# A graph kernel: attribute split moved and double-buffered, destination one-hots moved to ScalarE, two rows opened early at each step of layer 1

## The chip, the cores and the metric

The kernel runs on one core of one Trainium2 chip. The metric is the device time of one launch in microseconds (us). Before the change the median of three runs is 2406.2 us (2404.22 to 2410.39). The profiled execution took 2411.98 us, with a span of 2410.1 us from its first to its last instruction.

## What is computed

A two-layer graph network on 6250 nodes with 48 features and 206250 edges, sorted by destination. Layer 0 computes one gated message per edge and sums the messages by source node. Layer 1 runs five propagation steps over the same graph. Cut to the core:

```python
# layer 0, h = relu(layernorm(x))
gate = silu(edge_attr @ W1.T + b1) @ W2.T + b2            # 40 attributes per edge
gate = gate + sum(emb[z[src]] * (emb[z[dst]] @ adaptW.T))
msg  = gate * h[dst] * (cutoff(distance) * mult[dst])
agg  = segment_sum(msg, src) / segment_sum(mult[dst], src)
x    = x + layernorm(h + agg) * gamma + beta
# layer 1, h = relu(layernorm(x)); row, col = edges and one loop per node
w = dinv[row] * dinv[col]
for _ in range(5):
    h = 0.2 * segment_sum(w * h[row], col) + 0.8 * h0     # h0 is the h before the loop
x = x + h
```

## The kernel before

**Tiling.** Nodes are 49 tiles of 128 (TILES). Edges are padded to 1616 chunks of 128. Sixteen chunks make one of 101 pairs (PAIRS), the unit in which layer 0 processes edges.

**Stage A, the long middle of the launch.** Two jobs run interleaved. The first job counts, for each pair of node tiles, how many edges go from one node to another, and writes this count matrix to memory (counts_d, 8-bit); layer 1 multiplies by it. It runs in 25 blocks of eight turns. In a turn (function turn of each engine) VectorE makes the one-hot tiles hot_tile, hot_low and twice hot_mult (lines 1101 to 1107); TensorE makes 16 products into counts for one half, 16 into ps_tot, and 16 into counts for the other half (lines 952, 958); ScalarE copies each half out of counts (line 888), and TensorE may start the second half only when the first is copied (c_took). After turn 7 SyncE waits until ScalarE has copied all of the block, stores it with two DMAs (line 804), waits until they have landed (line 807), and only then goes on in its list.

The second job is layer 0's edge work. Its steps are the "points" (i, k) of each engine's function point, k from 0 to 3. A block has the points of five pairs, j = 0 to 4, all of them written between the turns in one fixed order that is the same on every engine (POINTS). With T for a turn and jk for point k of the j-th pair of the block, the order is:

```
T0 00 01 02 | T1 03 10 | T2 11 12 13 | T3 20 21 | T4 22 23 30 | T5 31 32 | T6 33 40 41 | T7 42 43
```

For the index i of a point, the work of the engines is:

- k = 0. VectorE splits the attributes of pair i+4 (lines 1116 and 1120): rest_e = raw minus its upper half, then the lowest part = rest_e minus its upper half. TensorE moves pair i+3 into bank_a (function move, lines 963 to 966), after f_hot, f_fa, f_low. ScalarE copies early values into outrow (line 899).
- k = 1. VectorE makes the place one-hots of pair i+4 (line 1124). ScalarE copies the two upper parts and the facts of pair i+4 into parts (lines 904 to 906). TensorE takes out facts, spreads the destination ids of pair i+2 over all partitions into bank_c (line 1003, signals f_acr), makes ranks, features (line 971, needs hot_dst, signals f_feat) and gates (line 1016, needs hid) of pair i+1.
- k = 2. ScalarE copies bank_a of pair i+3 into chosen (line 911). TensorE makes the hidden layer (line 1024). SyncE waits for f_feat and loads dwin of pair i+3 (line 811). VectorE has nothing.
- k = 3. ScalarE applies Silu (line 916), copies run and early values (lines 919, 923, 924). SyncE waits for f_fa and loads raw of pair i+6 (line 814). VectorE does a chain of small steps (lines 1134 to 1160) that needs TensorE's ranks and gates of the same i, and then hot_dst, the one-hot of the destination ids of pair i+2 (line 1163).

There is one rest_e and there are two buffers each of raw and parts. An engine's list is in order: whatever waits holds all that is behind it on that engine. Blocks 0 to 19 carry the points; blocks 1 to 18 are run two at a time by a hardware loop. Blocks 20 to 24 carry the last points and then the tile points of layer 0, which the change leaves alone.

**Stage B, layer 1.** Each of five steps (it) takes 7 rounds of 7 row blocks. For each row block TensorE makes 49 products (line 1517) of a count tile in ring, an 8-bit ring of seven slots that SyncE refills with 784 KB per slot (line 1426, after d_free), with a tile of u_hl. The seven row blocks of a round go to two PSUM banks, four rows and three rows (PARTS). ScalarE copies the lower half of a finished bank (line 1487), VectorE adds and makes the new 16-bit values of u_hl for the next step (lines 1591 to 1601, ten signals on d_dve in each round). A step begins when all rows of the step before are made (d_u).

Of the kernel before, what the change touches and what calls it, by code (L numbers as in the profile page):

```python
# [8 lines left out]
P = 128  # L9
# [54 lines left out]
def gnn_kernel(nc, x, src, dst, dist, attr_r, attr_t, mult_n, types, w1t, b1, w2e, emb, emb_t, adapt_t, gamma, beta,  # L64
               edge_pairs, dst_rows, dst_heads, dst_rounds, mult_rows, out):
    ctx = ExitStack()
    with ctx:
# [8 lines left out]
        def sem(name):  # L76
            return ctx.enter_context(nc.semaphore(name))

        def tiles(ap):
# [90 lines left out]
        d_free, d_u, d_dve, d_sq, d_ac, d_chk, d_same, d_ok = (  # L170
            sem("d_" + n) for n in ("free", "u", "dve", "sq", "ac", "chk", "same", "ok"))
# [7 lines left out]
        f_rest, f_low, f_fa, f_ev, f_fact = (sem("f_" + n) for n in ("rest", "low", "fa", "ev", "fact"))  # L179
# [340 lines left out]
        with ExitStack() as both:  # L520
# [182 lines left out]
            total = sb("total", [P, 1])  # L703
            w1s = sb("w1s", [3 * R, H])
# [28 lines left out]
            rest_e = spare[:, firsts[1]:firsts[2]].rearrange("p (c r) -> p c r", r=R)  # L733
            rest_up = spare[:, firsts[1]:firsts[2]].bitcast(BF).rearrange("p (c r x) -> p c r x", r=R, x=2)[:, :, :, 1]
# [142 lines left out]
            def _(act):  # L877
# [15 lines left out]
                def point(i, b, k):  # L893
# [6 lines left out]
                    if k == 1 and inside(i, 4):  # L900
# [4 lines left out]
                        nc.scalar.activation(parts[:, b, :, R:2 * R], rest_up, ACT.Copy)  # L905
# [32 lines left out]

                act.wait_ge(s_load, 16 * (len(loads) + 5))
# [134 lines left out]
            def _(dve):  # L1074
# [6 lines left out]
                dve.wait_ge(s_load, 16 * (len(loads) + 5))  # L1081
                link(V.tensor_copy(w1x[:, 0, :], w1s[:]))
# [297 lines left out]
        with ExitStack() as st:  # L1380
# [123 lines left out]
            def _(pe):  # L1504
                def with_matrix():
                    for it in range(STEPS):
                        pe.wait_ge(d_u, it + 1)
                        with pe.Fori(0, ROUNDS) as r:
                            n = r + it * ROUNDS
                            for k, (j0, nj) in enumerate(PARTS):  # L1510
                                pe.wait_ge(d_bank[k], n + 1)
                                for j in range(j0, j0 + nj):
                                    wide = 2 * H + (1 if it == 0 else 0)
# [180 lines left out]
```

## Time and profile before

| | value |
|---|---|
| median of three runs | 2406.2 us |
| the profiled execution | 2411.98 us, span 2410.1 us |
| TensorE (PE) busy | 1749.5 us, 73% |
| VectorE (DVE) busy | 1568.3 us, 65% |
| ScalarE (ACT) busy | 833.0 us, 35% |
| GpSimd (POOL) busy | 577.6 us, 24% |
| mean granted TensorE clock | 0.841 of full |

In all views PE is TensorE, PEld its weight loads, DVE VectorE, ACT ScalarE, POOL GpSimd, SP SyncE. Durations of successive instructions of one engine overlap a little, so a sum of durations is more than the time in which the engine was busy. The granted clock has two levels here, 0.50 (1.2 GHz) and 1.00 (2.4 GHz); a mean between them is time at each. A name ending in q stands for an engine's instruction queue, and "issue" for a wait that no recorded event ends. In the trace win names a shared buffer, which holds raw, rest_e, parts and the place one-hots.

### The profile page before, as it was taken

What the parts mean: (1) busy time and instruction counts of PE and PEld (TensorE: products, weight loads), DVE (VectorE), ACT (ScalarE), POOL (GpSimd) and SP (SyncE); (2) the same over time, 40 slices, a digit from 0 to 9 for tenths busy, and PEclk for the clock granted to TensorE, in tenths of its full rate; (3) what the DMA queues carried; (4) which work ended last, traced back from release to release, by engine and by line L of the source; (5) the groups of instructions that cost most, each with busy time, mean ns of one, the idle gap of its engine ahead of it and who ended that gap; (6) DMA issues with size and microseconds to landing.
All of it is one profiled execution on the core that took longest, in us unless ns stands there. A gap on an engine that the chain in (4) does not pass through costs nothing. (4 is left out here: it accounts for less than half of the span.)

```text
span 2410.1 us, 75586 instructions
## 1 busy us (share of the span) xinstructions
PE 1749.5 (73%) x30045; PEld 1529.7 (63%) x30045; DVE 1568.3 (65%) x3183; ACT 833.0 (35%) x1964; POOL 577.6 (24%) x519
## 2 busy tenths in 40 slices
PE   1302288787877878787878876767535999999996
PEld 1300166666666666666666665666535999999996
DVE  4634988787888878788878967878785222222223
ACT  0113165555555555555555643333321000000000
POOL 2872024343434333343334440000000000000000
PEclk9999988888888788788788965565657999999998
DMA  7991022222223222222223213332316999899996
GB/s 217 389 209 44 19 79 93 85 86 91 84 86 113 85 91 92 85 93 85 83 85 93 94 71 114 110 101 91 109 46 246 364 339 375 335 376 342 346 361 206
DMA packets 150818, 386.49 MB, mean 160 GB/s; under 512 B 63773, under 2 KB 65341, under 8 KB 150317
## 3 DMA queue, kind: packets, MB, share of 16 engines
q1 hardware_dynamic: 133716, 345.96, 41.8%
q0 software_dynamic: 16848, 36.97, 4.6%
q8 instruction: 181, 2.97, 0.5%
q14 instruction: 73, 0.60, 0.1%
HBM read 280.67 MB, written 102.19 MB: 159 GB/s over the span
## 5 line engine op out<-in xcount | busy, mean ns | idle before, releaser
L852 POOL DMA_INDIRECT by_tile<-outrow,sidx x404 | 446.7, 1106 | 786.7 <-ACT outrow L899 501.8
L1517 PE MATMUL ps_u<-u_hl,ring 128*128 128x96 f16 (+1 forms) x12005 | 540.3, 208 | 71.2 <-DVEq L1578 57.1
L1517 PEld LDWEIGHTS ps_u<-u_hl,ring 128*128 128x128 fp8e4 x12005 | 538.9, 98 | 72.6 <-issue 72.6
L888 ACT ACTIVATE full<-counts 128x392 fp8e4<-128x392 f32 x800 | 354.3, 495 | 649.1 <-PE counts L952 634.0
L952 PE MATMUL counts<-hot_tile,hot_low 64*128 64x49 f16 x6400 | 276.2, 195 | 270.9 <-DVE hot_mult L1106 229.0
L952 PEld LDWEIGHTS counts<-hot_tile,hot_low 64*128 64x128 f16 x6400 | 231.9, 102 | 363.1 <-issue 208.5
L1103 DVE TENSOR_TENSOR hot_low<-cols,e_low 128x2048 f16<-128x2048 f16 x200 | 243.8, 1219 | 0.0
L958 PE MATMUL ps_tot<-hot_mult,hot_low 128*128 128x98 f16 x3200 | 224.8, 234 | 0.0
L1591 DVE TENSOR_TENSOR t_sb<-ps_u,low_sum 128x192 f32<-128x192 f32 x70 | 23.2, 331 | 294.7 <-ACT low_sum L1487 294.7
L1106 DVE TENSOR_TENSOR hot_mult<-hot_tile,e_mult 128x784 f16<-128x784 f16 x400 | 207.4, 560 | 0.0
L1487 ACT ACTIVATE low_sum<-ps_u 128x192 f32<-128x192 f32 x70 | 21.8, 312 | 533.2 <-PE ps_u L1517 533.2
L958 PEld LDWEIGHTS ps_tot<-hot_mult,hot_low 128*128 128x128 f16 x3200 | 189.6, 112 | 10.1
L965 PEld LDWEIGHTS bank_a<-win 128*126 128x126 bf16 x1616 | 140.1, 166 | 12.1 <-issue 6.7
L965 PE MATMUL bank_a<-win 128*126 128x128 bf16 x1616 | 139.3, 251 | 0.0
L1016 PE MATMUL bank_b<-w2s,hid 49*128 49x48 f32 x808 | 126.5, 303 | 0.0
L1101 DVE TENSOR_TENSOR hot_tile<-cols,e_tile 128x784 f16<-128x784 f16 x200 | 111.9, 559 | 20.0 <-issue 19.4
L1124 DVE TENSOR_TENSOR win<-cols_b,place 128x2048 bf16<-128x2048 bf16 x101 | 123.1, 1219 | 0.0
L1016 PEld LDWEIGHTS bank_b<-w2s,hid 49*128 49x128 f32 x808 | 113.2, 214 | 7.5
L607 PE MATMUL rank<-keep,below 128*128 128x202 f16 x8 | 4.3, 535 | 128.2 <-DVE keep L649 128.2
L1024 PE MATMUL bank_d<-chosen,w1x 120*48 120x512 bf16 x303 | 95.2, 428 | 0.0
L1134 DVE CAST moved<-bank_e 128x12 f16<-128x12 f32 x101 | 16.9, 168 | 116.1 <-PE bank_e L981 116.1
L1116 DVE TENSOR_TENSOR win<-win 128x640 f32<-128x640 f32 x101 | 82.6, 818 | 9.1 <-DMA win<-in_attr_r 7.0
(287 smaller groups left out, 2541.2 us busy)
## 6 DMA issues: line engine op xcount, KB each, us to landing
ring<-counts_d SPq DMA_DIRECT2D x245, 784.0 KB, 5.9
counts_d<-full SPq DMA_DIRECT2D x50, 784.0 KB, 4.8
win<-in_attr_r SPq DMA_DIRECT2D x101, 320.0 KB, 3.1
by_tile<-zrows SPq DMA_DIRECT2D x14, 1848.0 KB, 19.4
win<-by_tile SPq DMA_DIRECT2D x98, 264.0 KB, 2.9
by_tile<-outrow,sidx POOLq DMA_INDIRECT x404
dwin<-by_dst SPq DMA_DIRECT2D x101, 60.0 KB
by_dst<-drow SPq DMA_DIRECT2D x1, 2940.0 KB, 21.0
```

Source lines behind the costliest of these rows:

```text
L852: pool.indirect_dma_start(by_tile[c // 2][:, :], bass.IndirectOffsetOnAxis(ap=sidx[:, b, c:c + 1], axis=0), outrow[:, b, c, :], None).then ...
L888: last = nc.scalar.activation(full[:, slot, h, :, w0:w0 + 8], counts[:, i, 0:8 * TILES].rearrange("p (w t) -> p t w", w=8), ACT.Copy, scal ...
L952: last = nc.tensor.matmul(counts[:, w // 8, (w % 8) * TILES:(w % 8 + 1) * TILES], hot_low[edges, t % 2, w // 2, :, w % 2], hot_tile[edges, ...
L958: nc.tensor.matmul(ps_tot, hot_low[:, t % 2, w // 2, :, w % 2], hot_mult[:, t % 2, w // 2, :, :, w % 2], start=False, stop=False)
L965: nc.tensor.matmul(bank_a[0:WIDE, BANDS[k]:BANDS[k] + ROOM], parts[:, b, k, :], here[:, k // 2, :, k % 2], start=False, stop=False)
L1016: last = nc.tensor.matmul(ps_gate[:, c, :], hid[:, c * P:(c + 1) * P], w2s[:], start=True, stop=True)
L1024: last = nc.tensor.matmul(ps_h[0:H, :], w1x[:, h, :], chosen[0:3 * R, b, :], start=(h == 0), stop=(h == 2))
L1101: V.tensor_tensor(hot_tile[:, t % 2], columns(half, TILES), pairs(e_tile[:, bass.ds(col, WPT)], half, TILES), ALU.is_equal).then_inc(c_key, 1)
L1103: V.tensor_tensor(hot_low[:, t % 2], columns(half, P), pairs(e_low[:, bass.ds(col, WPT)], half, P), ALU.is_equal)
L1106: last = V.tensor_tensor(hot_mult[:, t % 2, :, k], hot_tile[:, t % 2], pairs(e_mult[k][:, bass.ds(col, WPT)], half, TILES), ALU.mult)
L1124: V.tensor_tensor(hot[:, b], cols_b[:].unsqueeze(1).to_broadcast([P, BATCH, ROOM, 2]), pairs(flat[:, bass.ds((i + 4) * (2 * BATCH), 2 * BA ...
L1517: last = nc.tensor.matmul(ps_u[k][:, j - j0, 0:wide], ring[:, j, t * P:(t + 1) * P], u_hl[:, it % 2, t, 0:wide], start=(t == 0), stop=(t = ...
```

## The change

1. The split (new function split) is made at k = 2 instead of k = 0, for pair i+5 instead of i+4, and rest_e has two buffers, of which rest_1 is new. The first pair is split at the first point. SyncE's list stays as it was.
2. hot_dst is no longer made by VectorE. ScalarE makes it at the head of its k = 3: Square of the difference of bank_c and the partition's number into the new tile apart, then Relu of one minus that. Signals are f_apart between the two and f_hott after them.
3. In steps 1 to 4 of layer 1, TensorE makes the first 42 of the 49 products of row block 0, and then of row block 4, before it waits for d_u: their operands are the rows of the first six rounds. The first round of these steps stands outside the loop.
4. A semaphore (d_same) is replaced by a third count on c_sum.

```diff
@@ allocation
+            neg_p = sb("neg_p", [P, 1])
+            apart = sb("apart", [P, 4 * P], BF)
-            rest_e = spare[:, firsts[1]:firsts[2]].rearrange("p (c r) -> p c r", r=R)
+            rest_all = [spare[:, firsts[1]:firsts[2]], sb("rest_1", [P, 2 * BATCH * R])[:]]
+            rest_e = [part.rearrange("p (c r) -> p c r", r=R) for part in rest_all]
@@ scalar, point
-                        nc.scalar.activation(parts[:, b, :, R:2 * R], rest_up, ACT.Copy)
+                        nc.scalar.activation(parts[:, b, :, R:2 * R], rest_up[b], ACT.Copy)
...
                     if k == 3 and inside(i, 2):
+                        act.wait_ge(f_acr, i + 3)
+                        if not (isinstance(i, int) and i < -1):
+                            act.wait_ge(f_feat, i + 2)
+                        nc.scalar.activation(apart[:], bank_c[:], ACT.Square, bias=neg_p[:]).then_inc(f_apart, 1)
+                        act.wait_ge(f_apart, i + 3)
+                        nc.scalar.activation(hot_dst[:].rearrange("p c e -> p (c e)"), apart[:], ACT.Relu, bias=onesf[:, 0:1], scale=-1.0).then_inc(f_hott, 1)
                         act.wait_ge(f_h, i + 3)
@@ vector, point
+                def split(q, x):
+                    dve.wait_ge(f_raw[x], every(q, x, 16))
+                    if not (isinstance(q, int) and q < 2):
+                        dve.wait_ge(f_fa, q - 1)
+                        dve.wait_ge(f_low, q - 1)
+                    V.tensor_tensor(rest_e[x], raw[:, x], raw_up[:, x], ALU.subtract).then_inc(f_rest, 1)
+                    if not (isinstance(q, int) and q < 2):
+                        dve.wait_ge(f_move, q - 1)
+                    dve.wait_ge(f_rest, q + 1)
+                    V.tensor_tensor(parts[:, x, :, 2 * R:3 * R], rest_e[x], rest_up[x], ALU.subtract).then_inc(f_low, 1)
...
-                    if k == 0 and inside(i, 4):
-                        dve.wait_ge(f_raw[b], every(i + 4, b, 16))
-                        if not (isinstance(i, int) and i < -3):
-                            dve.wait_ge(f_fa, i + 4)
-                            dve.wait_ge(f_low, i + 4)
-                        V.tensor_tensor(rest_e, raw[:, b], raw_up[:, b], ALU.subtract).then_inc(f_rest, 1)
-                        if not (isinstance(i, int) and i < -2):
-                            dve.wait_ge(f_move, i + 3)
-                        dve.wait_ge(f_rest, i + 5)
-                        V.tensor_tensor(parts[:, b, :, 2 * R:3 * R], rest_e, rest_up, ALU.subtract).then_inc(f_low, 1)
+                    if k == 0 and isinstance(i, int) and i == -LEAD:
+                        split(0, 0)
...
+                    if k == 2 and inside(i, 5):
+                        split(i + 5, 1 - b)
...
-                        if inside(i, 2):
-                            dve.wait_ge(f_acr, i + 3)
-                            V.tensor_scalar(hot_dst[:], bank_c[:].rearrange("p (c e) -> p c e", c=4), pidx_f[:], None, ALU.is_equal).then_inc(f_hott, 1)
@@ tensor, layer 1
+                    def begin(it, n, k, j0):
+                        pe.wait_ge(d_bank[k], n + 1)
+                        pe.wait_ge(d_in[j0], n * 16 + 16)
+                        products(it, n, j0, j0, k, 0, TILES - RING)
...
+                            pe.wait_ge(d_dve, (it * ROUNDS - 1) * 10)
                             for k, (j0, nj) in enumerate(PARTS):
+                                begin(it, it * ROUNDS, k, j0)
+                            pe.wait_ge(d_u, it + 1)
+                            for k, (j0, nj) in enumerate(PARTS):
+                                row_group(it, it * ROUNDS, k, j0, nj, True)
+                        with pe.Fori(1 if it else 0, ROUNDS) as r:
+                            for k, (j0, nj) in enumerate(PARTS):
+                                row_group(it, r + it * ROUNDS, k, j0, nj, False)
```

## Rows read from the trace of the kernel before

**Rows 1.** Busy time by stage; columns: stretch, length, engines (instructions), clock, DMA, GB/s.

```profile
293.00:1396.00 1103.00, 887.54 (x12685) 712.93 (x12683) 916.51 (x1818) 613.60 (x1526) 425.18 (x384) 0.83 0.27 89
1835.00:2390.00 555.00, 540.17 (x12005) 538.86 (x12005) 135.52 (x428) 21.99 (x70) 0.00 (x0) 0.98 0.93 348
```

**Rows 2.** Groups of VectorE, 330 to 1410 us: busy, mean ns | idle before.

```profile
L1116 DVE TENSOR_TENSOR win<-win 128x640 f32<-128x640 f32 x96 | 78.5, 818 | 7.0 <-DMA win<-in_attr_r 7.0
L1163 DVE TENSOR_SCALAR hot_dst<-bank_c,pidx_f 128x512 bf16<-128x512 f32 x98 | 72.7, 742 | 0.0
L1134 DVE CAST moved<-bank_e 128x12 f16<-128x12 f32 x97 | 16.3, 168 | 114.5 <-PE bank_e L981 114.5
```

**Rows 3.** Order in time on VectorE, 719 to 735 us: start, duration, work.

```profile
721.57 0.56 DVE L1101 TENSOR_TENSOR hot_tile<-cols,e_tile 128x784 f16<-128x784 f16 x1
...
724.13 0.82 DVE L1116 TENSOR_TENSOR win<-win 128x640 f32<-128x640 f32 x1
...
726.87 0.56 DVE L1101 TENSOR_TENSOR hot_tile<-cols,e_tile 128x784 f16<-128x784 f16 x1
...
733.18 0.83 DVE L1116 TENSOR_TENSOR win<-win 128x640 f32<-128x640 f32 x1 [1.25 <-DMA win<-in_attr_r]
```

**Rows 4.** Order in time on SyncE at the ends of three blocks.

```profile
665.14 1.51 SPq L804 DMA_DIRECT2D counts_d<-full  x2
674.03 0.35 SPq L814 DMA_DIRECT2D win<-in_attr_r  x1
...
723.06 0.90 SPq L804 DMA_DIRECT2D counts_d<-full  x2
730.31 0.35 SPq L814 DMA_DIRECT2D win<-in_attr_r  x1
...
777.54 1.11 SPq L804 DMA_DIRECT2D counts_d<-full  x2
```

**Rows 5.** Order in time on TensorE: the turns at 737.57, 748.90 and 756.63 us.

```profile
737.57 0.84 PE L952 MATMUL counts<-hot_tile,hot_low 64*128 64x49 f16 x16 [2.80 <-DVE hot_mult L1106]
740.54 0.27 PE L999 MATMUL bank_e<-ident_b,chosen 126*128 126x6 bf16 x4
...
748.90 0.84 PE L952 MATMUL counts<-hot_tile,hot_low 64*128 64x49 f16 x16 [2.74 <-DVE hot_mult L1106]
...
756.63 0.58 PE L952 MATMUL counts<-hot_tile,hot_low 64*128 64x49 f16 x16
758.81 0.83 PE L1024 MATMUL bank_d<-chosen,w1x 120*48 120x512 bf16 x3
```

**Rows 6.** Order in time on ScalarE, 715 to 721 us.

```profile
716.47 0.67 ACT L916 ACTIVATE hid<-bank_d,b1s 48x512 f32<-48x512 f32 x1
...
720.29 0.89 ACT L888 ACTIVATE full<-counts 128x392 fp8e4<-128x392 f32 x2 [0.68 <-PE counts L952]
```

**Rows 7.** Groups of ScalarE, the whole launch: busy, mean ns | idle before.

```profile
L916 ACT ACT_TABLE_LOAD x1 | 1.3, 1283 | 0.0
```

**Rows 8.** Waits of TensorE, 1830 to 2400 us: total, times, longest.

```profile
PE ps_u L1517 <- DVEq L1603: 13.9, 4, 3.6
```

**Rows 9.** The chain that ended last, 1820 to 2411 us: start, length, work.

```profile
1949.44 106.61 PE ps_u L1517 x2401
2280.92 17.91 PE ps_u L1517 x343
```

**Rows 10.** Order in time on ScalarE in a step: one round apart.

```profile
2034.63 0.33 ACT L1487 ACTIVATE low_sum<-ps_u 128x192 f32<-128x192 f32 x1 [8.29 <-PE ps_u L1517]
2049.65 0.33 ACT L1487 ACTIVATE low_sum<-ps_u 128x192 f32<-128x192 f32 x1 [8.29 <-PE ps_u L1517]
```

**Rows 11.** Stretches of 2 and 15 us within steps, columns as in the first group.

```profile
2281.00:2283.00 2.00, 2.00 (x27) 2.00 (x27) 0.00 (x0) 0.00 (x0) 0.00 (x0) 0.50 0.78 322
2025.00:2040.00 15.00, 15.00 (x348) 15.00 (x345) 3.90 (x12) 0.62 (x2) 0.00 (x0) 1.00 0.98 381
```

**Rows 12.** DMA issues: count, KB each, median us to landing.

```profile
ring<-counts_d SPq DMA_DIRECT2D x245, 784.0 KB, 5.9
```

More of the change, by code:

```diff
@@ L169, in gnn_kernel @@
         d_lo, d_bank = ([sem(f"d_{n}{k}") for k in range(2)] for n in ("lo", "bank"))
-        d_free, d_u, d_dve, d_sq, d_ac, d_chk, d_same, d_ok = (
-            sem("d_" + n) for n in ("free", "u", "dve", "sq", "ac", "chk", "same", "ok"))
+        d_free, d_u, d_dve, d_sq, d_ac, d_chk, d_ok = (
+            sem("d_" + n) for n in ("free", "u", "dve", "sq", "ac", "chk", "ok"))
         s_fin = sem("s_fin")
@@ L178, in gnn_kernel @@
             sem("f_" + n) for n in ("hot", "move", "m16", "ids", "acr", "hott", "feat", "rank", "run", "prod", "posf", "pos", "hmc", "ej"))
-        f_rest, f_low, f_fa, f_ev, f_fact = (sem("f_" + n) for n in ("rest", "low", "fa", "ev", "fact"))
+        f_rest, f_low, f_fa, f_ev, f_fact, f_apart = (sem("f_" + n) for n in ("rest", "low", "fa", "ev", "fact", "apart"))
         f_h, f_hid, f_gate, f_m1, f_late, f_zero = (sem("f_" + n) for n in ("h", "hid", "gate", "m1", "late", "zero"))
@@ L1081, in _ @@
                 dve.wait_ge(s_load, 16 * (len(loads) + 5))
+                link(V.tensor_scalar(neg_p[:], pidx_f[:], -1.0, None, ALU.mult))
                 link(V.tensor_copy(w1x[:, 0, :], w1s[:]))
@@ L1505, in with_matrix, with products @@
                 def with_matrix():
+                    def products(it, n, j, j0, k, t0, t1):
+                        wide = 2 * H + (1 if it == 0 else 0)
+                        for t in range(t0, t1):
+                            last = nc.tensor.matmul(ps_u[k][:, j - j0, 0:wide], ring[:, j, t * P:(t + 1) * P],
+                                                    u_hl[:, it % 2, t, 0:wide], start=(t == 0), stop=(t == TILES - 1))
+                        return last
+                    def begin(it, n, k, j0):
+                        pe.wait_ge(d_bank[k], n + 1)
+                        pe.wait_ge(d_in[j0], n * 16 + 16)
+                        products(it, n, j0, j0, k, 0, TILES - RING)
@@ new lines, in row_group @@
+                    def row_group(it, n, k, j0, nj, begun):
+                        if not begun:
+                            pe.wait_ge(d_bank[k], n + 1)
+                        for j in range(j0, j0 + nj):
+                            first = TILES - RING if begun and j == j0 else 0
+                            if not first:
+                                pe.wait_ge(d_in[j], n * 16 + 16)
+                                pe.sem_inc(s_mark, 1)
+                            products(it, n, j, j0, k, first, TILES).then_inc(d_free, 1)
@@ L1506, in with_matrix @@
                     for it in range(STEPS):
-                        pe.wait_ge(d_u, it + 1)
-                        with pe.Fori(0, ROUNDS) as r:
-                            n = r + it * ROUNDS
+                        if it == 0:
+                            pe.wait_ge(d_u, 1)
+                        else:
+                            pe.wait_ge(d_dve, (it * ROUNDS - 1) * 10)
                             for k, (j0, nj) in enumerate(PARTS):
-                                pe.wait_ge(d_bank[k], n + 1)
-                                for j in range(j0, j0 + nj):
-                                    wide = 2 * H + (1 if it == 0 else 0)
-                                    pe.wait_ge(d_in[j], n * 16 + 16)
-                                    pe.sem_inc(s_mark, 1)
-                                    for t in range(TILES):
-                                        last = nc.tensor.matmul(ps_u[k][:, j - j0, 0:wide], ring[:, j, t * P:(t + 1) * P],
-                                                                u_hl[:, it % 2, t, 0:wide], start=(t == 0), stop=(t == TILES - 1))
-                                    last.then_inc(d_free, 1)
+                                begin(it, it * ROUNDS, k, j0)
+                            pe.wait_ge(d_u, it + 1)
+                            for k, (j0, nj) in enumerate(PARTS):
+                                row_group(it, it * ROUNDS, k, j0, nj, True)
@@ L1533, in _ @@
                 pe.wait_ge(d_chk, 1)
-                nc.tensor.matmul(ps_same[:], ones1[:], same_d[:], start=True, stop=True).then_inc(d_same, 1)
+                nc.tensor.matmul(ps_same[:], ones1[:], same_d[:], start=True, stop=True).then_inc(c_sum, 1)
                 pe.wait_ge(d_ok, 1)
```

5 lines of the change are left out of this document (3 added, 2 removed).

## The prediction

> **What bounds the kernel now.** I read the busy times by stage first. Stage A takes 1103 us of the 2410 with VectorE busy 83% and TensorE 80% at a mean clock of 0.83, and neither is full; stage B takes 555 us with TensorE busy 97%, at 0.98 [rows 1]. So stage B is TensorE's, and stage A is read from its order in time.
>
> There VectorE's waits come first: 114.5 us for TensorE's ranks (line 1134), and only 7.0 us for the raw attributes [rows 2]. Then one end of a block is followed through the engines. All times below are counted from C, the moment when SyncE starts the store of a block's counts (723.06 us). SyncE's next load of attributes leaves at C+7.2 after a store that lands quickly, and at C+8.9 after a slow one (665.14 to 674.03 us) [rows 4]. The load is at VectorE at C+10.1 [rows 3], so it takes 2.9 us. VectorE reaches it only 1.25 us early, since T0, a split, place one-hots, T1 and the chain of 03 come before it [rows 3]: this is the load with the least slack in a block. Next, TensorE's turns. At C+14.5 it starts T2 after a wait of 2.80 us and at C+25.8 T3 after one of 2.74; both turns run cold, the first in 2.97 us, where a warm one at 756.63 takes 2.18 [rows 5]. From C to C is 57.9 us after a slow store and 54.5 after a quick one [rows 4], 56.2 in the mean.
>
> **The split and its place.** An operation costs 0.82 us, two make 1.6 [rows 2]; their number stays. At 12, 22, 32 and 42 the split now stands behind place one-hots or a turn and ahead of the chain at k = 3, so some of the 114.5 us of waiting for ranks is filled. In return, the split that needs the late load moves from 10 to 02, in front of 03 and T1. SyncE's list is not moved: that load still waits for the whole store. VectorE gets to 02 early. Behind the last turn stand the split of 42 (1.6), the chain of 43 (1.6, estimated: 731.93 less 726.87 is T1, 2.56, and 03 with hot_dst, 2.5; without hot_dst's 0.74 it is some 1.7), T0 of 2.56 (721.57 to 724.13) and one-hots of 1.1 (726.87 less 724.13, less 1.6) [rows 2, 3]. It is there at about C+3, as TensorE needs some 4 us from the last turn to the store, and then waits about 7 us, until C+10.1, or C+11.8 after a slow store. Queued behind are T1, for which TensorE and then ScalarE wait, the chain of 03, and T2. TensorE still has T0 and the points 00, 01 and 02 until about C+7.
>
> From C+10.1 I walk on. Split 1.6 and T1 2.6 bring TensorE its next turn at C+14.3. It has then been idle for some 7 us, much longer than before the cold turns of [rows 5], so it starts cold: 3.0 for T1, 2.3 for the move, 1.1 for ScalarE (below), 2.3 for T2, 2.3 for the ranks and gates of 11. That is C+25.3; 3.4 for VectorE's rest of 13 and T3 make C+28.7, where the kernel before has C+25.8. If T3 then runs warm, it wins back 1.6 to the turn behind the next gates (7.7 us, 748.90 to 756.63, in the cold case). It stands 1.3 late there, and ScalarE adds 0.9 in the later turns. A block after a quick store takes 54.5 + 2.3 = 56.8. From the arrival of the load that is 46.7; after a slow store it is 11.8 + 46.7 = 58.5, against 57.9. There are 19 ends of blocks with such a load, some 8 slow ones: 11 x 2.3 + 8 x 0.6 = 30 us. If T3 runs cold as before, 1.6 is to be added to each, 30 more. The wait ahead of T3 stays near 2.7 us, which was followed by a cold turn [rows 5], but TensorE works longer without a stop ahead of it; I take half. **The sum for stage A is 45 us longer.**
>
> **hot_dst.** VectorE is rid of 98 x 0.742 us in the window, about 0.66 each without the overlap, 3.3 in a block [rows 2]. Before, VectorE set the pace in turns 4 to 7; now TensorE and ScalarE do, so this I cost at nothing, and at 1.0 per block as the most that it could give there (TensorE's idle time in them is about 2). ScalarE gets a Square like its Silu, 0.67 [rows 6], and a Relu of about the same; the Relu waits for the Square, so 1.45 in all. That work is hidden as long as ScalarE is done before TensorE's next turn. From the Silu of 33 to the copy of T7 it has 3.8 us, of which 0.68 are free [rows 6]: 1.45 more makes that copy 0.8 late, and TensorE's second half waits for it. At T5 I find 0.1 late, at T2 1.1, because T2 follows T1 closely now. So 2.0 a block are in the walk; the bounds are 0 and 3.5 (38 us less, 28 us more over 19 blocks). The hidden layer's input and the destination ids are there before either is read, and the one-hots are ready earlier than before, which nobody waits for.
>
> VectorE's operation has a rule on its side. The Trainium skill, page ScalarE: Activation LUTs, section Rules for kernel authors, says to keep relu, max and the like on VectorE, and its section What ACT_TABLE_LOAD costs gives an ACTIVATE with a pointer bias 280 ns plus 0.833 ns per element, by estimate 707 ns at 512 elements for each of the two. The 0.67 us of the Silu row agree with it, and two of these against 0.742 us is the exchange made here; the sum by the page's price would be the same within 0.1 us a pair.
>
> **Tables.** A table load takes 1283 ns, and Silu's is loaded once in the launch [rows 7]. Between none and two loads per pair, I take none, as the copies that share the list with Silu need none either.
>
> The Trainium skill, page ScalarE: Activation LUTs, section Table sets: the hidden batching unit, says that cheap functions such as relu are in every set. No run here shows Relu yet; by that rule the cost is none.
>
> **The last points.** Blocks 20 on have five pairs' hot_dst less on VectorE, about 2 us won; nothing else is changed there.
>
> **Layer 1.** TensorE waits 13.9 us at four step changes, 3.5 each [rows 8], and starts cold after each: 0.50 in the first two microseconds [rows 11]. A round takes 15.02 us [rows 10]. Step 2 took 106.61 for seven, 1.5 too long; the first round of step 5 took 17.91, 2.9 too long [rows 9, 10]. With these two as the ends, four steps lose about 8.8. Now 84 products of 43.8 ns (15.02 us by 343) are 3.7 us of work, as long as the wait. The first 42 need only what is long there. The second 42 need bank 1, copied and added within a microsecond, and slot 4 of the ring: freed two rows (4.3 us) before the step's end, it lands 5.9 us later [rows 12], 1.6 after the end, while the first 42 last 1.8. So TensorE goes on at once and stays warm: 13.9 + 8.8, less 0.2 for each of the semaphores on the way, is 22 us won. The ends are 23 and 14 (the wait alone). More copies of the loop's code bound this by 0 to 5 us; I take 0.
>
> **Sum.** 45 longer in stage A, less 2 and 22, is 21 us longer: from 2412 us of the profiled execution to 2433, and from the median, 6 us lower, to 2427. About 0.3% (7 us) is what a measurement of this kernel can tell from no change.
>
> **Rivals.**
>
> VectorE's relief pays: this one ends faster. Its place are turns 2 to 7 of each block. It wins if ScalarE keeps out of TensorE's way (0 instead of 2.0) and TensorE stays warm at T3, with up to 1.0 of VectorE's time on the path. Stage A is then 30 - 38 - 19 = 27 us shorter, and the time 2406 - 27 - 24 = 2355. The point of decision for the launch is a cost of 1.2 us per block, below which layer 1 outweighs it; 1.25 us of slack at the load against 7 us of earlier use speaks against it, the 114.5 us of waiting that can be filled speak for it [rows 2, 3]. 0.34.
>
> The parts cancel: stage A costs 15 to 29 us, 0.8 to 1.5 per block, and layer 1 gives it back: 2406 within 7. 0.14.
>
> DMA sets layer 1's pace: the ring moves 381 GB/s at a share of 0.98 within a step [rows 11], and TensorE's waits at step changes are where it catches up. The gaps then come back as waits for d_in, and the 22 are not won: 2427 + 22 = 2449. Against it, the landing time of 5.9 us [rows 12] is less than half of a ring's turn of 15. 0.06.
>
> Square or Relu needs another table than Silu: 2 x 101 x 1.28 = 259 us on ScalarE in stage A, most of it seen: about 2640. 0.02.
>
> **How the numbers follow.** My forecast, 2427, has 0.44. The range reaches from 2355, VectorE's relief in full, to 2470: the forecast with both spells cold (15) and ScalarE's upper bound (28). Faster by over 0.3% has 0.34, within it 0.14, slower by over 0.3% 0.44 + 0.06 + 0.02 = 0.52.
>
> **What would show it.** In the changed kernel the wait of line 1116's successor for the attribute load goes from 7.0 us to about 19 x 7 = 130; if it is below 20, the step on the load is wrong. The distance from one store of counts to the next is 57 to 59 us, against 56.2. TensorE waits for hot_mult about 7 us once a block. Its waits for the copies of counts grow from a latency to over 1 us at T2 and T7. ScalarE's Square and Relu show some 0.7 us each and no table load. In layer 1, d_u's wait is gone, the clock is 1.00 throughout steps 2 to 5, and each lasts about 105 us. The prediction is wrong if the block gets shorter than 56, by VectorE's relief, or if ring loads end a wait of TensorE.

## The result and the profile after

The kernel became slower: 2501.4 us (median of three, 2498.7 to 2505.7; a fourth execution, in a slower state with 2994.9 us at a mean granted clock of 0.579, is left out) against 2406.5, ratio 1.039 with an interval of 1.037 to 1.041, so 94 us where 21 were forecast. The profiled execution has a span of 2504.0 us (before 2410.1).

First two stretches of the changed kernel: layer 1, then layer 1 from step 2 on. Columns are those of [rows 1].

```profile
1948.00:2484.00 536.00, 532.88 (x12005) 531.59 (x12005) 135.52 (x428) 21.50 (x69) 0.00 (x0) 0.99 0.95 360
2061.00:2484.00 423.00, 420.11 (x9562) 418.91 (x9561) 108.04 (x333) 17.14 (x55) 0.00 (x0) 1.00 0.95 362
```

Layer 1 starts at 1948.12 us (chain below), before at 1835.76: 112.4 us later. From there to the end of the span it is 555.9 us instead of 574.3, 18.5 shorter; -18.5 and 112.4 are the 94. So all of the loss lies ahead of layer 1. The same number of matmuls (12141) lies between the first store of counts and the 20th in both kernels, so these two windows hold the same work of TensorE:

```profile
331.57:1392.17 1060.60, 854.30 (x12141) 685.97 (x12141) 876.68 (x1749) 586.08 (x1464) 419.98 (x380) 0.83 0.28 90
```

```profile
331.29:1501.68 1170.39, 910.77 (x12141) 734.79 (x12141) 817.62 (x1655) 703.48 (x1654) 418.69 (x381) 0.76 0.26 82
```

The first is of the kernel before, the second of the changed one. And what TensorE waits for in these windows, before and then after (total us, times, longest):

```profile
PE counts L952 <- DVE hot_mult L1106: 149.0, 76, 5.1
PE counts L952 <- ACT full L888: 23.9, 116, 0.2
...
PE counts L952 <- issue: 10.9, 8, 1.7
PE bank_e L999 <- issue: 5.7, 19, 0.3
```

```profile
PE counts L962 <- DVE hot_mult L1117: 152.5, 49, 7.9
PE counts L962 <- ACT full L891: 59.3, 97, 3.5
PE bank_e L1009 <- issue: 31.3, 19, 1.7
...
PE counts L962 <- issue: 1.3, 2, 1.0
```

These waits and TensorE's busy time account, to within 2 us, for the 109.8 us by which the window grew. The waits for VectorE's one-hots grew by 3.5 only; they are fewer and longer. The waits for ScalarE's copies of counts grew by 35.4, those at line 1009 by 25.6, and 9.6 went away at "issue". The largest item, 56.5 us, is no wait: TensorE was busy 910.8 us instead of 854.3 with the same products, at a mean granted clock of 0.76 instead of 0.83.

The end of one block, at the same place in the loop as in the prediction's walk, is now at C = 761.45 us. SyncE's order:

```profile
761.45 2.11 SPq L807 DMA_DIRECT2D counts_d<-full  x2
769.96 0.35 SPq L817 DMA_DIRECT2D win<-in_attr_r  x1
...
822.76 2.07 SPq L807 DMA_DIRECT2D counts_d<-full  x2
```

The next distance is 61.3 us ([rows 4]: 57.9 and 54.5; means over 19 blocks 55.8 and 61.6). Then VectorE, which stands 11.1 us for that load:

```profile
772.93 0.83 DVE L1126 TENSOR_TENSOR rest<-win 128x640 f32<-128x640 f32 x1 [11.10 <-DMA win<-in_attr_r]
```

TensorE in the same block, answering to [rows 5]: T1 cold at C+15.9, ScalarE late in T2, T3 cold at C+30.1, the stop at point 41, and T7 cold.

```profile
777.32 0.84 PE L962 MATMUL counts<-hot_tile,hot_low 64*128 64x49 f16 x16 [5.42 <-DVE hot_mult L1117]
...
783.05 0.60 PE L962 MATMUL counts<-hot_tile,hot_low 64*128 64x49 f16 x16
785.15 0.60 PE L962 MATMUL counts<-hot_tile,hot_low 64*128 64x49 f16 x16 [0.63 <-ACT full L891]
...
791.54 0.84 PE L962 MATMUL counts<-hot_tile,hot_low 64*128 64x49 f16 x16 [2.73 <-DVE hot_mult L1117]
...
815.67 0.24 PE L1009 MATMUL bank_e<-ident_b,chosen 126*128 126x6 bf16 x4 [1.65 <-issue]
...
818.46 0.86 PE L962 MATMUL counts<-hot_tile,hot_low 64*128 64x49 f16 x16
```

ScalarE ahead of that stop. TensorE goes on when run has been copied out of bank_e, 815.34 to 815.57, since point 41 writes the facts into bank_e; the trace puts this wait down to "issue":

```profile
813.42 0.69 ACT L919 ACTIVATE apart<-bank_c,neg_p 128x512 bf16<-128x512 f32 x1
814.14 0.72 ACT L921 ACTIVATE hot_dst<-apart,onesf 128x512 bf16<-128x512 bf16 x1
814.77 0.67 ACT L925 ACTIVATE hid<-bank_d,b1s 48x512 f32<-48x512 f32 x1
815.34 0.23 ACT L928 ACTIVATE run<-bank_e 128x100 f16<-128x100 f32 x1
```

Groups of VectorE in 330 to 1502 us (busy, mean ns | idle before), answering to [rows 2], and of ScalarE in the whole launch, answering to [rows 7]:

```profile
L1126 DVE TENSOR_TENSOR win<-win 128x640 f32<-128x640 f32 x48 | 39.4, 821 | 84.2 <-DMA win<-in_attr_r 84.2
L1126 DVE TENSOR_TENSOR rest<-win 128x640 f32<-128x640 f32 x47 | 38.5, 820 | 101.6 <-DMA win<-in_attr_r 101.6
L1150 DVE CAST moved<-bank_e 128x12 f16<-128x12 f32 x95 | 16.0, 168 | 67.6 <-PE bank_e L991 66.6
```

```profile
L921 ACT ACTIVATE hot_dst<-apart,onesf 128x512 bf16<-128x512 bf16 x101 | 72.9, 722 | 3.3
L919 ACT ACTIVATE apart<-bank_c,neg_p 128x512 bf16<-128x512 f32 x101 | 70.4, 697 | 0.0
...
L925 ACT ACT_TABLE_LOAD x1 | 1.3, 1283 | 0.0
```

In the chain of layer 1 there is no stop of 3.5 us at a step any more [rows 8, 9]. TensorE stands five times for 2.7 us in all, at most 1.1, and no load of the ring ends a wait of it:

```profile
1948.12 112.68 PE ps_u L1522 x2443
...
2088.60 0.44 issue
2089.04 102.93 PE ps_u L1522 x2346
```

### The profile page after: what moved, and what is told of

It reads as the page before. It is cut to its first block and busy times, and to the rows that moved or that the text cites. A ratio compares the mean times of both kernels' runs of the same rounds, so it can differ in the third digit from the quotient of the medians.

```text
span 2504.0 us, 75772 instructions
## 1 busy us (share of the span) xinstructions
PE 1795.5 (72%) x30045; PEld 1568.4 (63%) x30045; DVE 1504.5 (60%) x3083; ACT 957.8 (38%) x2166; POOL 574.1 (23%) x519
## 5 line engine op out<-in xcount | busy, mean ns | idle before, releaser
L1522 PE MATMUL ps_u<-u_hl,ring 128*128 128x96 f16 (+1 forms) x12005 | 532.9, 207 | 60.5 <-DVEq L1612 57.5
L1522 PEld LDWEIGHTS ps_u<-u_hl,ring 128*128 128x128 fp8e4 x12005 | 531.6, 98 | 61.7 <-issue 61.5
L962 PE MATMUL counts<-hot_tile,hot_low 64*128 64x49 f16 x6400 | 294.2, 201 | 303.8 <-DVE hot_mult L1117 234.7
L962 PEld LDWEIGHTS counts<-hot_tile,hot_low 64*128 64x128 f16 x6400 | 251.3, 107 | 398.2 <-issue 196.0
L968 PE MATMUL ps_tot<-hot_mult,hot_low 128*128 128x98 f16 x3200 | 245.4, 247 | 0.0
L968 PEld LDWEIGHTS ps_tot<-hot_mult,hot_low 128*128 128x128 f16 x3200 | 208.2, 120 | 10.9
L975 PEld LDWEIGHTS bank_a<-win 128*126 128x126 bf16 x1616 | 158.2, 184 | 14.6 <-issue 11.0
L975 PE MATMUL bank_a<-win 128*126 128x128 bf16 x1616 | 156.4, 269 | 0.0
L1126 DVE TENSOR_TENSOR rest<-win 128x640 f32<-128x640 f32 x50 | 41.0, 820 | 102.1 <-DMA win<-in_attr_r 102.1
L1126 DVE TENSOR_TENSOR win<-win 128x640 f32<-128x640 f32 x51 | 41.9, 821 | 84.2 <-DMA win<-in_attr_r 84.2
```

Source lines behind the costliest of these rows:

```text
L962: last = nc.tensor.matmul(counts[:, w // 8, (w % 8) * TILES:(w % 8 + 1) * TILES], hot_low[edges, t % 2, w // 2, :, w % 2], hot_tile[edges, ...
L968: nc.tensor.matmul(ps_tot, hot_low[:, t % 2, w // 2, :, w % 2], hot_mult[:, t % 2, w // 2, :, :, w % 2], start=False, stop=False)
L975: nc.tensor.matmul(bank_a[0:WIDE, BANDS[k]:BANDS[k] + ROOM], parts[:, b, k, :], here[:, k // 2, :, k % 2], start=False, stop=False)
L1522: last = nc.tensor.matmul(ps_u[k][:, j - j0, 0:wide], ring[:, j, t * P:(t + 1) * P], u_hl[:, it % 2, t, 0:wide], start=(t == 0), stop=(t = ...
```

## The experiments

Two causes were set against each other for stage A: the split at 02, which waits for a load that SyncE issues behind the store, and the Square and Relu, which make ScalarE late. A third, the clock, could multiply either. All ratios are to the kernel before on the same chip. The last column is the mean distance of two stores of counts, from the first to the 20th, in the profiled execution.

| kernel | us | ratio (95%) | block, us |
|---|---|---|---|
| before | 2406 | 1 | 55.8 |
| changed | 2501.4 | 1.039 (1.037 to 1.041) | 61.6 |
| layer 1's part alone (l1_only) | 2389.5 | 0.992 (0.990 to 0.993) | 56.0 |
| split alone (split_only) | 2445.9 | 1.014 (1.012 to 1.016) | 57.6 |
| hot_dst alone (hot_only) | 2459.3 | 1.020 (1.018 to 1.022) | 58.0 |
| split and layer 1 (no_hot) | 2425.5 | 1.009 (1.006 to 1.012) | 57.4 |
| hot_dst and layer 1 (no_split) | 2443.1 | 1.017 (1.015 to 1.019) | 58.0 |
| changed, late store (late_store) | 2416.2 | 1.003 (1.002 to 1.004) | 57.0 |
| changed, run copied first (run_first) | 2495.8 | 1.040 (1.037 to 1.043) | 60.9 |
| changed, zero products (warm_fill) | 2531.5 | 1.053 (1.050 to 1.057) | 62.9 |
| split, layer 1, late store (best) | 2355.4 | 0.980 (0.977 to 0.984) | 54.9 |
| layer 1, late store (l1_late) | 2347.4 | 0.978 (0.975 to 0.980) | 54.0 |
| the same, 1.14 us of pad (l1_late_pad) | 2405.1 | 1.000 (0.998 to 1.002) | 57.1 |
| layer 1, late wait for landing (l1_defer) | 2361.0 | 0.983 (0.981 to 0.984) | 54.1 |

### Each part alone

Kernel before plus item 3 of the change:

```diff
-                    for it in range(STEPS):
-                        pe.wait_ge(d_u, it + 1)
...
+                    def begin(it, n, k, j0):
+                        pe.wait_ge(d_bank[k], n + 1)
...
+                        products(it, n, j0, j0, k, 0, TILES - RING)
```

> The kernel before with the change in layer 1 alone. Every theory expects the same: the changed kernel's layer 1 is 535.9 us long against 554.4, so this kernel should be 18 us faster than before, about 2388 us. If layer 1 gained only because its start fell otherwise, or its first products outside the loop cost something elsewhere, it is under 10 us.

It gained 20 us (0.83%), and layer 1 itself, from its first product to the end of the span, became 20 us shorter too. In the profiled executions of the runs below it gains 16 to 18 us where stage A is changed as well, so it hardly depends on the rest.

Kernel before plus item 1:

```diff
-                    if k == 0 and inside(i, 4):
...
+                    if k == 2 and inside(i, 5):
+                        split(i + 5, 1 - b)
```

> The kernel before with the split moved to k = 2 and two buffers of rests, and nothing else. Theory A (the load theory: the split at 02 waits for the attribute load that SyncE issues behind the store of the block, and T1 waits behind it): all of the 112 us that stage A grew by, less what ScalarE's part is: 2480 to 2510 us, with blocks of 60 to 61.5 us. Theory B (the ScalarE theory: Square and Relu stand in front of the copies of counts, and that made the blocks longer): 2400 to 2420 us, blocks of 56.

Its two largest waits of VectorE on a load, 131.9 us in 20, are close to the forecast 130:

```profile
DVE rest L1120 <- DMA win<-in_attr_r: 70.4, 10, 8.0
DVE win L1120 <- DMA win<-in_attr_r: 61.5, 10, 7.5
DVE moved L1144 <- PE bank_e L985: 30.9, 25, 3.3
```

VectorE's waits for ranks fell from 116 to 31 us, as the move was meant to do, and the kernel still lost 1.4%, 33 us. A new wait stands beside them: the second operation of the split waits for TensorE's move of the same index (f_move), 27 us. The time lies between the ranges of the two theories.

Kernel before plus item 2 and the second buffer of rests:

```diff
+                        nc.scalar.activation(apart[:], bank_c[:], ACT.Square, bias=neg_p[:]).then_inc(f_apart, 1)
...
+                        nc.scalar.activation(hot_dst[:].rearrange("p c e -> p (c e)"), apart[:], ACT.Relu, bias=onesf[:, 0:1], scale=-1.0).then_inc(f_hott, 1)
...
-                            V.tensor_scalar(hot_dst[:], bank_c[:].rearrange("p (c e) -> p c e", c=4), pidx_f[:], None, ALU.is_equal).then_inc(f_hott, 1)
```

> The kernel before with the destination one-hots on ScalarE, and nothing else but the second buffer of rests, which is used but has no wait to take away at k = 0. Theory A: VectorE has 3.3 us less in a block and the late load has its old place, so blocks of 54 to 56 us, 2370 to 2410 us in all. Theory B: blocks of 59 us and more, 2460 us and more.

It lost 2.0%, 48 us, with 15 us of waits for the load. VectorE got no further by its relief: it waited 190 us for TensorE's ranks instead of 116. TensorE waited for ScalarE:

```profile
DVE moved L1148 <- PE bank_e L991: 189.7, 98, 5.4
...
PE counts L962 <- ACT full L891: 75.1, 130, 3.4
PE bank_e L1009 <- issue: 37.5, 22, 2.9
```

So neither cause is the whole one, and they cost in different ways. From the first store to the 20th hot_only takes 41.8 us more than the kernel before, and TensorE is busy 41.5 us longer with the same products (895.8 against 854.3): nearly all of it is products at the lower clock. In split_only it is 5.3 of 34.2 us, and the rest is waiting. The changed kernel less one part each:

> The changed kernel with the destination one-hots back on VectorE: the move of the split and the early rows of layer 1 alone. It tells whether the two parts of stage A add up. If they do, it is the kernel with the split alone (2445.9) less 20 for layer 1: 2425 us, ratio 1.008, and the changed kernel is then 78 us above it where the one-hots alone cost 49 to 57. If layer 1 was not additive, it lies elsewhere.

> The changed kernel with the split back at the step ahead of turn 1's one-hots, still with the two buffers of rests: destination one-hots on ScalarE and the early rows of layer 1. If the layer's part adds up, 2459.3 less 20 = 2439 us, ratio 1.013; the changed kernel (2503) is then 64 us above it, where the split alone cost 36 to 40: the rest, some 25 to 30 us, is what each part costs more in the presence of the other.

Against l1_only the split costs 42 us here and hot_dst 61, by ratio, and both together 4.7%, 114. The remainder of the sum is 11 us; without layer 1 the parts are 33 and 48, 81 together, and 33 are left over. Each of these sums is uncertain by some 10 us (the intervals of the table), so the 11 alone would show nothing. From the first store to the 20th in the profiled executions the remainders are 41 and 34 us. The two parts together cost more than apart, by some 10 to 40 us.

### The store moved behind points 42 and 43

SyncE's block end is moved from turn 7 to turn 0 of the next block. The loads of points 42 and 43 then pass it.

```diff
                 def turn(b, slot, first, t):
-                    if t == TURNS - 1:
-                        sp.wait_ge(c_took, b * (2 * TURNS) + 2 * TURNS)
...
+                    if t == 0 and not first:
+                        store_before(b, 1 - slot)
+                def store_before(b, was):
+                    sp.wait_ge(c_took, b * (2 * TURNS))
...
+                    sp.wait_ge(c_stored[was], b * 16 + (0 if was else 16))
```

> The changed kernel with SyncE's store of a block's counts put behind the points 42 and 43, so that the attribute load leaves ahead of the store and not behind its landing. Nothing is left out. Theory A: the wait of the split at 02 (186 us in all, 23 times) goes to under 30 us and the blocks fall from 61.5 us to 55 or less, 2370 to 2390 us in all. Theory B: the blocks stay at 59 us or more, 2455 us and more.

The waits for attributes fell from 186 us to 1.6, and 87 us of the changed kernel's loss of 94 went away. The time is still above the 2370 to 2390 us of theory A, since ScalarE's part is in it. With hot_dst back on VectorE as well (best) another 54 us are gained:

> The changed kernel with hot_dst back on VectorE and the store of counts put behind the points 42 and 43: both causes are taken away, and the split's new place and layer 1's change stay. Theory A and B together: no split waits for its load, nothing new stands on ScalarE, so stage A is as before or shorter by some of the waits for ranks: 2350 to 2390 us. If the split at k = 2 costs by itself (its second half waits for TensorE's move of the same i), it is slower than the 2389.5 us of the kernel with layer 1 alone.

And the control, which has no split moved at all:

> The kernel before with layer 1's change and the store of counts put behind the points 42 and 43. It tells what the later store does by itself where the split has its old place: in that kernel the late load costs only 7 to 10 us of waits, so 2380 to 2395 us by every theory; if the later store costs (ScalarE's copies wait for a free half of the buffer, or SyncE's next loads stand behind it), it is over 2400 us.

This one was a miss for me: it is the fastest of all, 2.2% below the kernel before. The late store is worth 1.4%, 34 us, to a kernel in which VectorE waits 10 us for loads, and the split's move gains nothing even where its load is early (best, 0.980 against 0.978). The traces show why. From the first store to the 20th VectorE's waits for ranks fall from 96.2 us in l1_late to 16.7 in best, but the second operation of the split, which needs TensorE's move of the same index, waits in their place:

```profile
DVE win L1128 <- PE bank_a L974: 107.4, 38, 5.2
```

### Copy of run ahead of Square and Relu

```diff
                     if k == 3 and inside(i, 1):
                         act.wait_ge(f_prod, i + 2)
                         nc.scalar.activation(run16[:], ps_rank[:, :, 2, :], ACT.Copy).then_inc(f_run, 1)
+                    if k == 3 and inside(i, 2):
...
+                        nc.scalar.activation(apart[:], bank_c[:], ACT.Square, bias=neg_p[:]).then_inc(f_apart, 1)
```

> The changed kernel with Square and Relu put behind the copy of run in ScalarE's k = 3, so that run and the hidden layer's input no longer stand behind them; nothing else is changed. Theory C (the consumer that was overlooked is the copy of run: TensorE stops 1.65 us ahead of its facts at point 41 of every block and runs T7 cold behind it): that stop goes, T7 runs at 1.00 and the blocks lose 2 to 3 us, 2440 to 2465 us in all. Theory D (only ScalarE's whole work ahead of the next turn counts, whatever its order): no change within 10 us of 2503, and the stop stays or moves to the features, which wait for hot_dst.

Next to the changed kernel no difference is shown (1.040 against 1.039). The stop of 1.65 us is gone, and a new one stands one instruction further, for hot_dst, which is made from the bank_c that line 1015 writes anew:

```profile
PE bank_c L1015 <- ACT hot_dst L929: 19.8, 19, 1.0
```

### Zero products to hold the clock

```diff
+                        if fill_now[0]:
+                            for _ in range(100):
+                                nc.tensor.matmul(ps_tot, zero16[:], zero16[:, 0:2 * TILES], start=False, stop=False)
```

> The changed kernel with 100 further products of zeros into ps_tot (they add nothing) behind point 02 on TensorE, once in each of blocks 0 to 19, inside the stop before T1. Theory E (the cold clock of T1, the move and T2 behind that stop is a good part of the cost): T1 and the move run at 1.00, 1.5 to 2.5 us won in a block, 2455 to 2475 us. Theory F (the clock matters little, as VectorE needs the time to the next turn anyway, or products of zeros do not hold the clock): 2495 us and more.

The clock was held for T1 and the first half of T2, and the kernel lost 34 us more. TensorE's order in a block that starts at 773.55 us:

```profile
783.93 4.51 PE L1041 MATMUL ps_tot<-zero 128*128 128x98 f16 x100
788.43 0.60 PE L965 MATMUL counts<-hot_tile,hot_low 64*128 64x49 f16 x16
...
792.63 0.60 PE L965 MATMUL counts<-hot_tile,hot_low 64*128 64x49 f16 x16 [0.43 <-DVE hot_mult L1123]
...
795.49 0.84 PE L965 MATMUL counts<-hot_tile,hot_low 64*128 64x49 f16 x16 [1.42 <-ACT full L894]
...
803.97 0.84 PE L965 MATMUL counts<-hot_tile,hot_low 64*128 64x49 f16 x16 [2.08 <-DVE hot_mult L1123]
```

T2 comes at C+19.1 instead of C+21.6; about 1 us of this is the load, which left at C+7.2 in this block instead of C+8.5. There ScalarE, which does Square, Relu and Silu behind T1, is late by 1.42 us instead of 0.63, the clock falls, and T3 is at C+30.4, where it was at C+30.1. So where the cold spell is shortened, ScalarE's lateness takes its place. In the other half of the blocks, which start with a loop edge, T1's one-hots are ready before the zero products end, and most of these blocks take 66.2 us. The run shows that this remedy fails here, not that the clock costs nothing.

### What a small lateness costs

l1_late against l1_only asks for an explanation: how can 10 us of waits for loads cost 34 us? In [rows 5] T2 stands 2.80 us, 1.25 of them for the load [rows 3], and runs cold at 0.84. In l1_late, with the load in time, the same T2 (C+13.3), its second half, and the gates of point 11 behind it:

```profile
721.61 0.60 PE L956 MATMUL counts<-hot_tile,hot_low 64*128 64x49 f16 x16 [1.56 <-DVE hot_mult L1110]
...
723.27 0.85 PE L956 MATMUL counts<-hot_tile,hot_low 64*128 64x49 f16 x16
...
726.20 1.09 PE L1020 MATMUL bank_b<-w2s,hid 49*128 49x48 f32 x8
```

The pad puts 1.14 us of VectorE's work ahead of that turn, into a buffer that nothing reads, and changes nothing else:

```diff
+                    if t == 2:
+                        V.tensor_tensor(waste[:], columns(half, P), pairs(e_low[:, bass.ds(col, WPT)], half, P), ALU.is_equal)
```

> The kernel before with the early rows of layer 1 and the late store (2347 us, ratio 0.978), plus one VectorE operation more per block of 50 batches' edges: the low one-hots of turn 2 (128x2048, 1.14 us from start to start) are written a second time into a buffer that nothing reads. It asks what a small lateness of VectorE costs there. In the kernel before, each block without the loop's edge had 1.25 us of waiting for the attribute load at this very place, TensorE then stood 2.80 us and did turn 2 and the move after it at the 0.84 and 1.49 us of the low clock; in the kernel with the late store the stop is 1.56 us and turn 2 ran at 0.60. Theory 'the lateness costs itself': 19 blocks x 1.14 = 22 us, about 2369 us, and turn 2 stays at 0.60 in the blocks without the edge. Theory 'the lateness is multiplied by the clock': about 3.1 us per block without the edge (54.5 against 51.4) and 1.1 to 3 in the others, 40 to 60 us in all, 2385 to 2405 us, and turn 2 at 0.84 us.

It cost 53 to 58 us (by ratio and by median), all that the late store had won and 19 us more. Between the first and the 20th store, 19 pads are 21.7 us and the blocks became 57.7 longer: each microsecond counts 2.7 times. TensorE's busy time for the same products shows how much of it is the clock, l1_late first, then the pad:

```profile
329.50:1356.29 1026.79, 819.31 (x12141) 661.08 (x12141) 875.03 (x1749) 584.96 (x1464) 416.69 (x380) 0.87 0.29 93
```

```profile
329.31:1413.79 1084.48, 864.07 (x12141) 692.23 (x12141) 897.78 (x1768) 585.51 (x1464) 416.71 (x380) 0.83 0.27 88
```

TensorE is busy 44.8 us longer, with the same products at the lower clock. The block at 724.37 us shows where it matters. T2, after a stop of 2.47 us, is warm in its first half and cold in its second, as in l1_late; but here the gates of point 11 are cold too:

```profile
740.10 0.60 PE L957 MATMUL counts<-hot_tile,hot_low 64*128 64x49 f16 x16 [2.47 <-DVE hot_mult L1113]
...
741.76 0.84 PE L957 MATMUL counts<-hot_tile,hot_low 64*128 64x49 f16 x16 [0.22 <-ACT full L893]
...
744.82 1.94 PE L1021 MATMUL bank_b<-w2s,hid 49*128 49x48 f32 x8
```

VectorE waits for exactly these gates before it can make T3's one-hots, 1.60 us where they are cold and mostly 0.38 where they are warm. At point 11 it waits 1.5 us or more in 17 of the 19 blocks of the kernel before, in 4 of l1_late and in 16 with the pad. Its waits for gates between the first and the 20th store, l1_late first, then the pad:

```profile
DVE early L1157 <- PE bank_b L1020: 25.8, 49, 1.6
```

```profile
DVE early L1160 <- PE bank_b L1021: 44.1, 57, 1.6
```

They grew by 18.3 us, the waits for ranks by 18.0 (96.2 to 114.2), and VectorE's own work by 22.8 with the pad. That is 59 against the 57.7, so the lateness is multiplied in this loop: a late VectorE lets TensorE's clock fall, and slow ranks and gates make VectorE late again. The same two waits are 14.1 and 16.4 us shorter in l1_late than in l1_only. With the 9.9 us for loads they come to 40 us, against the 36.9 by which these blocks became shorter.

Last, which part of the store holds the loads. The store stays where it was, and only the wait for its landing goes to turn 3 of the next block:

```diff
+                    if t == 3 and not first:
+                        landed(b, 1 - slot)
                     if t == TURNS - 1:
...
-                        sp.wait_ge(c_stored[slot], b * 16 + (16 if slot else 32))
...
+                def landed(b, was):
+                    sp.wait_ge(c_stored[was], b * 16 + (0 if was else 16))
```

> The kernel before with the early rows of layer 1, its store at the old place in SyncE's queue, and only the wait for the store's landing moved: to turn 3 of the next block. The loads for the features and attributes no longer stand behind the landing, but behind the store's descriptors. If the wait for the landing is what makes the loads late, this does what the late store did: 2340 to 2355 us, no wait for the attribute load, and blocks without the loop's edge at 51.4 us. If the gain of the late store came from where the store itself stands, the loads stay at 7.2 to 8.9 us after it and the time stays near 2389 us.

The loads leave 2.7 to 4.0 us after the store's start instead of 7.0 to 9.1, the blocks without a loop edge take 51.0 to 51.6 us instead of some 54.5, and the time is 0.983 (2361 us, a little above the expected range). So it is the wait for the landing. The late store has 0.5% more. It does not have it in these 19 blocks, whose mean is 54.0 us there and 54.1 here: in the profiled executions 13 us lie between the 20th store and layer 1. Why is open.

## Why the prediction was wrong

**Right.** The direction, with 0.52 on slower. The new place of the split waits for the load behind the store: 130 us forecast, 132 with the split alone, 186 with both parts. The rival of VectorE's relief fell as its counter-argument said. ScalarE's Square and Relu take 697 and 722 ns and no table load. The Trainium skill, page ScalarE: Activation LUTs, section What ACT_TABLE_LOAD costs, gives 707 by estimate, and the trace agrees. By the same page of the Trainium skill, section Table sets: the hidden batching unit, relu is in every set, and the trace agrees in that line 921 has no table load. TensorE is cold at T1, which starts at C+15.9 (C+14.3 forecast, the rest being the later load). Layer 1 gained 18.5 to 20 us where 22 were forecast; the sign of 1.00 for the clock came true, and the stops that are left are 0.4 to 1.1 us long where I took 0.2. DMA sets nothing there: a round still takes 15.0 us and a ring slot lands 6.0 us after its issue [rows 12]; in the runs with layer 1's part TensorE waits at most 0.9 us in all for the ring.

**Wrong: stage A, 45 us forecast, 114 measured** (changed against l1_only). The distance of two stores, forecast as 57 to 59 us, is 61.6. Through the block of the walk, which has no loop edge, the forecast was 2.3 us longer and 6.8 were measured (61.3 against 54.5; 7 in the mean of such blocks). Three terms were wrong there:

- *T3 at the low clock.* "If T3 runs cold as before, 1.6 is to be added to each, 30 more. [...] I take half": the changed kernel has T3 cold at 791.54 behind a wait of 2.73, just like the two cold turns in [rows 5], and its first half is cold in 16 of 19 blocks. The row was there and I bet against it; the missing half is 15 us.
- *The load.* I gave 11 blocks the quick store and C+7.2, but in the changed kernel the load leaves at C+8.5 or later in 15 of 19, and here it is used at C+11.5 instead of C+10.1: 1.4 us, some 15 us in those 11 blocks. With these two terms T4 should come 4.3 us later than before, and it comes 4.1 later. In most of these blocks it leaves at C+8.1 to C+8.9 also with hot_dst alone (hot_only), and at C+6.9 to C+7.5 with the split alone. Descriptors of 2.1 us instead of 0.9 are not the whole reason, as it leaves at C+8.6 or later also behind some of 0.9; why is open.
- *ScalarE, 2.0 per block, 38 us.* It measured 48 to 61. The step that failed is "The hidden layer's input and the destination ids are there before either is read, and the one-hots are ready earlier than before". I walked the readers of the new products and left out the reader of an old one that now stands behind them: the copy of run, for which TensorE stops 1.65 us at point 41 once a block, 25.6 us more than before in 19 blocks, with T7 cold behind it. From T6 to the next store the walked block loses 2.7 us where 0.9 were forecast for ScalarE's part in the later turns. run_first shows that changing the order alone does not help: Square, Relu, Silu and the copies fill ScalarE between T6 and point 41, and one of them is always late.

Without ScalarE's 2.0 per block the forecast for the split is 7 us, and 33 to 42 were measured. Alone it costs 3.1 us in a block without a loop edge and nothing in the others. Of the 3.1 the walk gives 0.3, the cold T3 1.6, and hot_dst, which in that run is still on VectorE ahead of T3, 0.7. The walk also left out that the second operation of the split waits for TensorE's move (34 us in the changed kernel).

Three more things were wrong or missing in the walk:

- *The clock.* The prediction priced a late turn at its lateness plus a cold spell where one was foreseen. The pad shows a factor of 2.7 for lateness at this place, and of 109.8 us lost in the 19 blocks 56.5 are products at the lower clock. Why the two parts cost more together than apart is not shown as a whole. The late load is one piece of it: the one-hots on ScalarE make it leave later, and only the split at 02 has to wait for it.
- *The two lengths of blocks.* I read 57.9 and 54.5 us as a slow and a quick store. Blocks 1 to 18 run two at a time by a hardware loop, and in every second block of before VectorE stands 2.1 to 3.3 us at T0, after the loop's edge:

```profile
778.30 0.57 DVE L1101 TENSOR_TENSOR hot_tile<-cols,e_tile 128x784 f16<-128x784 f16 x1 [2.18 <-issue]
```

  In l1_defer no load is late and the lengths are still 51.4 and 57.7. So the two lengths come with the loop's edge and not with the store, and my terms of 2.3 and 0.6 were tied to the wrong cause: in the changed kernel the blocks without an edge lost 7 us and those with one 3.6.
- *The last points.* Behind the 20th store 2.9 us were lost where 2 were to be gained, small beside the rest.

## What to carry to other kernels

Before a read is moved earlier, look at what its load waits behind in the queue that issues it: a queue that waits for a store to land holds every load behind it. Deferring that wait alone gained 22 us here (0.983 with layer 1's part, 0.992 without it), and moving the whole store 34. When work is given to an engine that looks idle by its busy share, walk every reader of what it already makes, not only the readers of the new product. In a loop of engines that alternate, price a microsecond of lateness ahead of TensorE by comparing its busy time for the same number of products: here it counted 2.7 times, as the slow products were the ones that the late engine waits for.

## What was unexpected of the hardware

The length of a stop alone does not tell what the granted clock does. After stops of 1.56 and 2.47 us it fell in the middle of T2, after 2.80 T2 was cold from its start, and the stop of 1.77 us ahead of T0 in the kernel before left T0 warm in some blocks and cold in others (836.85 us, 0.84). What counted was whether it was back before the gates: 1.14 us of extra work ahead of T2 was worth 3 us a block. With 4.5 us of products on zeros in the gap the clock was up for T1 and half of T2, but that bought no time. SyncE's two store DMAs took 0.9 us to issue in some blocks and 2.1 in others. In the block after the edge of the hardware loop an engine stands 2 to 4.6 us at "issue": VectorE in the kernel before (8 times, 19.4 us), and in the changed one ScalarE has 9 such waits between 330 and 1380 us, 28.4 us in all, 8 of them there.
